# Embedding gather, two CIN layers and an MLP on one core: all weights loaded at the start, the scratch written from ScalarE's queue

### What does this kernel compute?

```python
e = stack([tbl_f[ids[:, f]] for f in range(39)], axis=1)      # (1024, 39, 32)
conv1 = einsum('bid,bjd,ijk->bkd', e, e, W1.reshape(39, 39, 128))
hidden1, final1 = conv1[:, :64, :], conv1[:, 64:, :]
conv2 = einsum('bid,bjd,ijk->bkd', e, hidden1, W2.reshape(39, 64, 128))
z = sum(concatenate([final1, conv2], axis=1), axis=2)         # (1024, 192)
h = concatenate([z, dense_ctx], axis=1)
h = maximum(h @ W_top1 + b_top1, 0.0)
h = maximum(h @ W_top2 + b_top2, 0.0)
y = h @ W_top3                                                # (1024, 1)
```

### What was edited?

All weights are loaded at the start, ahead of everything else on ScalarE's queue, `w2` in one DMA instead of two. The writes of the scratch move from SyncE's queue to ScalarE's: granule 0's at the start, granule 1's after granule 0 is placed, granules 2 and 3 after granule 1, and then those of granule k+2 after granule k. SyncE waits for a granule's writes and loads. The arrays `w1fa` and `w1fb` are padded with zero rows from 109 to 112 partitions.

```diff
@@ SyncE
             sp.wait_ge(s_clear, 1)
-            def write_units(b):
-                sp.wait_ge(s_gath[b % NG], 16 * RUN * (b // NG + 1))
-                for k, group, row0, row1, p in unit_runs(b):
...
             for k in range(NK):
-                for b in range(last_batch(k - 1) + 1 if k else 0, last_batch(k) + 1):
-                    write_units(b)
-
                 sp.wait_ge(s_x[k % NX], written(k))
@@ ScalarE
-            def load_last_layers(k):
-                if k == 1:
-                    act.dma_start(w1f[:, :, :], w1fa).then_inc(s_w1f, 16)
...
+            act.dma_start(w2f[:, :, :].rearrange("p i m -> p (i m)"), w2.rearrange("p i m -> p (i m)")).then_inc(s_w2, 16)
+            act.dma_start(w1f[:, :, :].rearrange("p i m -> p (i m)"), w1fa.rearrange("p i m -> p (i m)")).then_inc(s_w1f, 16)
...
+            def write_units(b):
+                act.wait_ge(s_gath[b % NG], 16 * RUN * (b // NG + 1))
+                for k, group, row0, row1, p in unit_runs(b):
...
+                    act.dma_start(xs_d[k, row0:row1, cols], units[p:p + row1 - row0, :]).then_inc(s_x[k % NX], 16)
...
+            def write_granule(k):
+                for b in range(last_batch(k - 1) + 1 if k else 0, last_batch(k) + 1):
+                    write_units(b)
...
+            write_granule(0)
             for k in range(NK + 1):
                 if k > 0:
                     copy_hidden(k - 1)
...
                 if k < NK:
                     place_x(k)
-                    load_last_layers(k)
+                if k <= 1:
+                    write_granule(k + 1)
+                if 0 < k < NK - 2:
+                    write_granule(k + 2)
@@ TensorE
                     if c == 0:
-                        pe.wait_ge(s_w2, 32)
+                        pe.wait_ge(s_w2, 16)
```

More of the change, by code:

```diff
@@ new lines, in _ @@
+            act.dma_start(w1f[:, :, :].rearrange("p i m -> p (i m)"), w1fa.rearrange("p i m -> p (i m)")).then_inc(s_w1f, 16)
+            act.dma_start(w1g[:, :, :].rearrange("p i m -> p (i m)"), w1fb.rearrange("p i m -> p (i m)")).then_inc(s_w1f, 16)
+            act.dma_start(wt2_sb[:, :, :].rearrange("p i m -> p (i m)"), wt2.rearrange("p i m -> p (i m)")).then_inc(s_mlp, 16)
+            act.dma_start(wt1c_sb[:, :], wt1c).then_inc(s_mlp, 16)
+            act.dma_start(wt1f_sb[:, :], wt1f).then_inc(s_mlp, 16)
@@ new lines, in _ @@
+            act.dma_start(f1_sb[FIN1:FIN1 + NCTX, :], ctxT).then_inc(s_mlp, 16)
+            act.dma_start(wt3_sb[:, :], wt3).then_inc(s_mlp, 16)
+            act.dma_start(bt1_sb[:, :], bt1).then_inc(s_mlp, 16)
+            act.dma_start(bt2_sb[:, :], bt2).then_inc(s_mlp, 16)
+            def write_units(b):
+                act.wait_ge(s_gath[b % NG], 16 * RUN * (b // NG + 1))
+                for k, group, row0, row1, p in unit_runs(b):
+                    cols = slice(group * RUNW, (group + 1) * RUNW)
+                    units = gath[:, b % NG, :, :].rearrange("p j d -> p (j d)")
+                    act.dma_start(xs_d[k, row0:row1, cols], units[p:p + row1 - row0, :]).then_inc(s_x[k % NX], 16)
+                    again0, again1 = rewritten(row0, row1)
+                    if again0 < again1:
+                        p += again0 - row0
+                        act.dma_start(xs_d[k, F + again0:F + again1, cols], units[p:p + again1 - again0, :]).then_inc(s_x[k % NX], 16)
@@ L553 @@
     w1v = w1.reshape(fields, fields, k1)[:, :, hidden:]
-    w1fa = np.zeros((96 + third, third, fin1), w1.dtype)
-    w1fb = np.zeros((96 + third, third, fin1), w1.dtype)
+    w1fa = np.zeros((112, third, fin1), w1.dtype)
+    w1fb = np.zeros((112, third, fin1), w1.dtype)
     for p0, n, i0 in [(0, fields, 2 * third), (64, 2 * third, third), (96, third, 0)]:
```

### Where does the old version spend its time?

One profiled execution on the slowest core, in us unless ns is written; L12 is line 12 of the kernel. 1 busy time (PEld: TensorE's weight loads), 2 busy tenths in 40 slices (PEclk: granted clock), 3 DMA queues, 4 the chain that ended last, 5 costly groups with the idle time before them and its releaser, 6 DMA issues.

```text
span 561.4 us, 7313 instructions
## 1 busy us (share of the span) xinstructions
PE 412.9 (74%) x2304; PEld 230.7 (41%) x2304; DVE 291.7 (52%) x457; ACT 290.5 (52%) x915; POOL 309.7 (55%) x324
## 2 busy tenths in 40 slices
PE   0007683525777688888888888888888898888868
PEld 0002331111323344445553444455535565465447
DVE  5306470606657368557576666756565665444400
ACT  0002564231666646665657666666574556656652
POOL 5777777777777575776777667777673000000000
PEclk9999698676999899999999999999999999999988
DMA  1074866586597787787878888887887765650000
GB/s 53 14 203 127 229 160 159 134 223 167 131 230 199 199 232 198 197 206 197 208 206 223 229 207 215 219 205 193 213 199 208 204 186 159 173 163 10 0 1 0
DMA packets 44208, 93.75 MB, mean 167 GB/s; under 512 B 14053, under 2 KB 19663, under 8 KB 44170
## 3 DMA queue, kind: packets, MB, share of 16 engines
q1 hardware_dynamic: 32170, 84.49, 55.6%
q0 software_dynamic: 10240, 5.26, 6.1%
q10 hardware_dynamic: 1760, 3.54, 2.2%
HBM read 85.64 MB, written 7.61 MB: 166 GB/s over the span
## 4 chain that ended last, share of the span: by engine, by line
PE 44%; DMA 19%; ACT 9%; SPq 9%; POOL 8%; DVE 6%; issue 5%
PE bank_H L368 21%; PE bank_C L368 14%; DMA op<-xs_d 10%; POOL gath L173 8%; SPq L203 7%; DMA xs_d<-gath 7%; PE bank_G L368 6%; DVE z L234 6%; ACT gq L266 3%; ACT pq L266 3%; ACT hx L266 2%; PE bank_T L375 2%; PE bank_X L383 1%; DMA gath<-in_table,ids_sb 1%; DMA base_sb<-in_base 1%
## 5 line engine op out<-in xcount | busy, mean ns | idle before, releaser
L234 DVE TENSOR_TENSOR z<-op 117x512 f32<-117x512 f32 x448 | 278.8, 695 | 227.0 <-DMA op<-xs_d 165.0
L173 POOL DMA_INDIRECT gath<-in_table,ids_sb x320 | 309.4, 967 | 117.2 <-issue 95.4
L368 PE MATMUL bank_H<-z,w1s 117*64 117x512 f32 x896 | 211.0, 618 | 2.3 <-DVE z L234 2.1
L368 PE MATMUL bank_G<-xblk,hx 128*103 128x156 f32 x512 | 85.2, 310 | 51.4 <-ACT gq L266 29.3
L368 PEld LDWEIGHTS bank_H<-z,w1s 117*64 117x64 f32 x896 | 61.6, 141 | 128.2 <-issue 81.6
L368 PEld LDWEIGHTS bank_G<-xblk,hx 128*103 128x103 f32 x512 | 68.7, 171 | 67.4 <-ACT gq L266 37.6
L266 ACT ACTIVATE pq<-bank_G 64x240 f32<-64x240 f32 (+1 forms) x192 | 64.6, 337 | 39.7 <-PE bank_G L368 37.0
L266 ACT ACTIVATE gq<-bank_G 39x156 f32<-39x156 f32 (+5 forms) x288 | 80.5, 279 | 3.4
L383 PE MATMUL bank_X<-ident_f,xh 103*128 103x103 f32 x128 | 18.4, 270 | 80.5 <-DMA xh<-xs_d 80.5
L266 ACT ACTIVATE xblk<-bank_X 32x156 f32<-32x156 f32 x256 | 74.3, 290 | 2.2
L266 ACT ACTIVATE h_sb<-bank_H 128x512 f32<-128x512 f32 x32 | 19.1, 598 | 72.5 <-PE bank_H L368 72.5
(11 more groups left out here) (21 smaller groups left out, 72.0 us busy)
## 6 DMA issues: line engine op xcount, KB each, us to landing
op<-xs_d SPq DMA_DIRECT2D x448, 156.0 KB
gath<-in_table,ids_sb POOLq DMA_INDIRECT x320
xh<-xs_d SPq DMA_DIRECT2D x64, 78.0 KB
xs_d<-gath SPq DMA_DIRECT2D x48, 80.0 KB
xs_d<-gath SPq DMA_DIRECT2D x56, 36.0 KB
w2f<-in_w ACTq DMA_DIRECT2D x2, 640.0 KB, 20.1
xs_d<-gath SPq DMA_DIRECT2D x8, 64.0 KB
wt_sb<-in_wt ACTq DMA_DIRECT2D x1, 512.0 KB
```

The lines of the kernel that those rows point to most:

```text
L173: pool.indirect_dma_start(out=gath[:, b % NG, j, :], out_offset=None, in_=table, in_offset=bass.IndirectOffsetOnAxis(ap=ids_sb[:, j, b:b + ...
L234: nc.vector.tensor_tensor(z[:, n, cols], op[:, k % NO, a, cols], op[:, k % NO, b, cols], ALU.mult).then_inc(s_z, 1)
L368: return nc.tensor.matmul(dst, lhsT, rhs, start=first, stop=last)
```

### What were the times without the change?

| | before |
|---|---|
| median of three runs | 564.29 us |
| the profiled execution's own time | 563.25 us |
| its span in the profile | 561.4 us |
| TensorE matmuls busy | 412.9 us (74%) |
| VectorE busy | 291.7 us (52%) |
| ScalarE busy | 290.5 us (52%) |
| GpSimd busy | 309.7 us (55%) |
| moved by DMA | 93.75 MB, mean 167 GB/s |
| TensorE busy, 60 to 120 us | 33.66 of 60 us |
| TensorE busy, 240 to 300 us | 53.26 of 60 us |

### What was expected?

SyncE's queue was taken to bound the kernel up to 255 us, then TensorE. About 19 us saved less some 5 us lost at the start gave about 14 us less: 550 us, 8 times in 10 between 532 and 565.

### What happened to the run time?

Run time went down by 5.0%.

The kernel after takes 535.06 us (median of four runs, 534.4 to 536.8) against 563.72 us for the kernel before beside it: a ratio of 0.950, with a 95% interval of 0.945 to 0.956. It is 28.7 us faster. The span of the profiled execution went from 561.4 to 535.0 us.

The account below looks back on a forecast made before the run.

Parts of the forecast that it names:

- Up to 255 us it alternates on SyncE's one queue ... 16.0 us apart per granule: Before 255 us, writes wait behind the previous granule's loads on SyncE; moving them saves about 19 us over nine granules.
- The new loop takes 13.9 us per granule: Up to 255 us, placing, write issue, write and loads take near 28 us per two granules, 13.9 per granule.
- The weights leave this stretch: The change takes the weight loads out of the stretch up to 255 us; no size was given.
- Some 5 us go at the start: At the start, granule 1's write now waits until granule 0 is placed, costing some 5 us, an estimate.
- The issue of the writes fits into ScalarE's waits: On ScalarE, 1.4 us of write issue per granule fit into the 2.3 us it waits for the main sum.
- The slower side: 15.6 us per granule behind 255 us: Behind 255 us, writes contending with loads take 15.6 us per granule instead of 14.8: 568 us; slower by over 0.5%: 0.18.

### Why was the prediction wrong?

The cause of the 28.7 us is the weights, not the scratch writes. With the weights alone moved and padded, and the writes left on SyncE, the kernel took 534.55 us, ratio 0.949; with the writes alone moved it took 568.05 us, slower by 0.9%.

Two costs of the late weights are told apart. The larger is `w1f` and `w1g`, which were issued behind granules 1 and 2 with 109 rows each. Padding them to 112 rows, with everything else of the kernel as it was, gave 548.6 us (ratio 0.973); with the other weights already early, the padding took the kernel from a ratio of 0.986 to 0.949. Their 218 packets ran between 72 and 137 us, at most two at a time, and in that stretch the DMA engines were busy for 0.66 of the time on average while granules 3 and 4 waited 18.48 and 20.93 us for their loads. The profile does not name the engine of a packet, but the packets themselves show that the scratch loads stood behind the weights on one engine. Between 98 and 101 us, while VectorE waited for granule 3's loads, ScalarE's queue started 12 packets, all of 3,328 bytes, and SyncE's 12 of its loads (nine of 4,096 bytes, three of 4); they took turns, the next one starting as the last ended, for 1.52 and 1.47 of the 3.00 us. Nothing else of these two queues was moving. The last packet of `w1f` is through at 101.6 us, and granule 3's products start at 101.84 us. The 30 small packets more that the padding brought fit the same reading. The Trainium skill states a rule for this, on the page "DMA: Bandwidth & Descriptors", section "Why a DMA increments its semaphore by 16 and not by 1": a DMA that SyncE or ScalarE issues runs on the largest number of engines, up to 16, that divides the outermost dimension of both sides, so that 127 partitions run on one. By that rule 109 rows, a prime number, run on 1 engine and 112 on 16; this case's traces agree, with those 30 packets and with at most 2 packets at a time against 13.

The smaller cost is the rest of the late weights. With 112 rows, moving the others to the start took the ratio from 0.973 to 0.949, about 14 us. With the padding alone, granule 4 starts 4.1 us later than with all weights early (113.47 and 109.40), granule 8 10.6 us later (173.97 and 163.38), and between them the others were loaded. The DMA engines were busy for 0.83 of the time between 113 and 174 us, against 0.80 with all weights early, and the 2.3 MB of the others at the 207 GB/s moved in the padded kernel between 72 and 137 us would be 11 us, an estimate. So in this part the bytes themselves are the likely cost; that is argued, and no run separated it further. The two gains taken singly come to 4.0% (2.7 and 1.4), together to 5.1%; the intervals are too wide to say whether they reinforce each other.

Now the prediction's steps.

- *"Up to 255 us it alternates on SyncE's one queue ... 16.0 us apart per granule", and the change gives back 2.1 us of it on each of nine granules.* This step failed: it took the pace for the price of the writes' place in SyncE's queue. With the weights early and the writes left there, the kernel was as fast as with both changes (534.55 and 535.06 us), so that place is worth nothing measurable. The 16.0 us are a mean over two different things. Before, granule 4 starts 29.7 us after granule 3 (131.56 and 101.84), and the eight granules from 4 to 12 are 14.3 us apart ((246.00 − 131.56) / 8). The excess is one stall next to the weights, not the queue's order; the gap before it, of 27.2 us from granule 2 to 3, lies ahead of the nine granules and was not counted at all.
- *The new loop takes 13.9 us per granule.* The number came out, 13.7 us after the change ((216.30 − 106.59) / 8), but not by that loop: with the writes still on SyncE and the weights early it is 13.8 us ((220.08 − 109.40) / 8), and the chain of waits of after goes through the loop only once.
- *The weights leave this stretch.* Named in the prediction, and left without a price. It was the whole gain. The stall stood in the chain of waits of before, where the loads took 17.62 and 22.82 us next to the weights, and 8.29 and 8.14 us later:

```profile
84.19 17.62 DMA op<-xs_d
...
122.53 22.82 DMA op<-xs_d
...
182.59 8.29 DMA op<-xs_d
...
237.83 8.14 DMA op<-xs_d
```

- *Some 5 us go at the start, since granule 1's write waits until granule 0 is placed.* Wrong, but small. SyncE issued that write at 47.25 us before, ScalarE at 46.53 us after. In both the last packet of the gather that it needs landed only just before, at 46.94 and 46.15 us.
- *The issue of the writes fits into ScalarE's waits.* Mostly right. Three times ScalarE was late for the copy of the main sum, behind its issues or the wait for a gather (17.3 us in all, 7.6 the longest), two of them early.
- *The slower side: 15.6 us per granule behind 255 us.* Right in sign, but much smaller. From the end of granule 12's main sum to the end of granule 31's it took 285.1 us after (15.0 per granule), against 280.5 us before (14.8) and 280.5 us with the weights alone, one execution of each. With the writes moved granule 12 starts 3.8 us earlier than with the weights alone (216.30 and 220.08), and behind it 4.6 us are lost: together nothing.

Forecast 550 us, with about 14 us of gain; measured 535.06 us. The 14 us are 19 us for the queue's order, which was worth nothing, less 5 us that were not lost. That the kernel did become faster was luck: the gain came from the part of the change that the sum put at nothing, and it was twice the size.

### What carries over to other kernels?

Look at the gaps between successive tiles one by one before you call their mean a pace: here two gaps of 27 and 30 us stood before eight of 14.3 on average, and they named the moment and so the culprit. A transfer on another queue can need the same DMA engine: here two loads of 109 rows, 354 KB each, took turns on one engine with the scratch loads of two granules and held each up by about 10 us, and three rows of padding in each were worth 2.7%. So look at the number of rows of a load, and at when it runs. A bundle of edits is worth splitting: one part here carried all of the gain, and the other, which the change's description names at greater length, carried none that could be measured.

### What did the runs show of the hardware that was not expected?

- A weight load of 354 KB with 109 rows, issued at 66.94 us, had its last packet at 101.6 us, 35 us later; with 112 rows it landed after 9.7 us, among the same scratch loads. On average the DMA engines looked far from full (0.66) while loads waited.
- Issuing behind such a transfer on the same queue can take long: with the writes alone moved to ScalarE, one issue of a scratch write took 11.54 us and another 4.46 us instead of about 0.3, and ScalarE stood idle for 15.61 us before its next copy.
- With the two arrays loaded at the start with 109 rows, granule 0 was 12 us late; all but 1.7 us of that was gone by granule 4, where the gathers set the pace: with the weights alone moved and padded, granule 4's writes are released by a gather that lands at 92.5 us, in the chain of waits, and that gather's last packet comes at 90.6 us there and at 91.1 us with 109 rows.
